# The local mask moves from VectorE's masked minimum into the score bank, by a bfloat16 identity product on TensorE

### What does this kernel compute?

```python
# layer 0 attention: 64 heads, window 128, sinks; then layernorm(x + attention)
# then a stack of DEPTH = 6 local layers, HEADS = 16, DIM_HEAD = 64, WINDOW = 32:
def local_attention(q, k, v):
    ...
    mask = (it < jb) | (it > jb + w) | (jb == -1)
    sim = jnp.einsum('bhwie,bhwje->bhwij', bq, bk2) * QK_SCALE      # 8.0
    sim = jnp.where(mask, -jnp.finfo(sim.dtype).max, sim)
    attn = jax.nn.softmax(sim, -1)
    out = jnp.einsum('bhwij,bhwje->bhwie', attn, bv2)
    return out.reshape(b, h, n, d)

def attn_layer(x, Wqkv, qs, ksc, Wo):
    q, k, v = ...                       # x @ Wqkv, by heads
    q = l2norm(q) * qs
    k = l2norm(k) * ksc
    q = q * cos * scale + rotate_half(q) * sin * scale
    k = k * cos * inv + rotate_half(k) * sin * inv
    out = local_attention(q, k, v)
    return out.transpose(0, 2, 1, 3).reshape(b, n, INNER) @ Wo

for i in range(DEPTH):
    x = attn_layer(shift_tokens(x), Wqkv[i], q_scale[i], k_scale[i], Wo[i]) + x
    x = ffn_layer(shift_tokens(x), ln_g[i], ln_b[i], W1[i], b1[i], W2[i], b2[i]) + x
```

### Which lines change?

For the local layers the mask is no longer added by VectorE. A bfloat16 identity and a bfloat16 copy of the mask, doubled for the two heads, are made once at the start. TensorE's score product stays open in its bank and a second product, identity times mask, is added into the same columns. VectorE takes one maximum for each of the two heads in one reduction from the bank and makes the bias from it with a small product, -max x row scale. ScalarE takes the exponential from the bank, with the row scale (q_scale, now +8/norm) as its scale. The scores' bank is therefore free only once the exponential has read it: TensorE's scores, and GpSimd's writes of q_scale, now wait for the exponentials (`exped`) where they waited for the masking (`masked`). The first phase computes as before.

```diff
@@ -67,9 +67,10 @@
         x_mid = sb("x_mid", [P, NT, DM])
         ident = sb("ident", [P, P])
         mask_w = sb("mask_w", [P, 384])
-        mask_l = sb("mask_l", [P, 288])
         zero_b = sb("zero_b", [1, 256], BF16)
         neg_half = sb("neg_half", [P, 16])
+        ident_b = sb("ident_b", [P, P], BF16)
+        mask_b = sb("mask_b", [P, 2 * 288], BF16)
 
         UG = 2 * (GP + 1) * P
         G1 = -(-2 * QKV // UG)
@@ -102,9 +103,11 @@
         v_a = v_both[:, 0:TT * KV * VW].rearrange("p (t g d) -> p t g d", t=TT, g=KV)
 
         s_m = sb("s_m", [P, 2, 512])
+        mask_l = s_m[:, 0, 0:288]
         p_e = sb("p_e", [P, 2, 512])
         p_t = sb("p_t", [P, 2, 512])
         row_min = sb("row_min", [P, 2 * LH])
+        row_max = sb("row_max", [P, 2 * LH])
         row_sink = sb("row_sink", [P, 2 * LH])
         row_esink = sb("row_esink", [P, 2 * LH])
         row_den = sb("row_den", [P, 2 * LH])
@@ -143,7 +146,7 @@
         ssum = sb("ssum", [P, 2, HC])
         sfl = sb("sfl", [P, 2, HC])
         rinv = sb("rinv", [P, 2, HC])
-        q_neg = sb("q_neg", [P, TT, LH])
+        q_scale = sb("q_scale", [P, TT, LH])
         v_l = v_both[:, :].rearrange("p (t h d) -> p t h d", t=TT, h=LH)
         qt_l = f_arena[:, 0:LP * S].rearrange("p (q s) -> p q s", s=S)
         kt_l = f_arena[:, LP * S:3 * LP * S].rearrange("p (q e s) -> p q e s", e=2, s=S)
@@ -190,8 +193,9 @@
                 h = H // 2
                 self.H = H
                 self.scores = sig(n + "scores", H, h + 1)
+                self.peak = sig(n + "peak", H)
                 self.masked = sig(n + "masked", 2 * H, 2 * H)
-                self.exped = sig(n + "exped", H, 2)
+                self.exped = sig(n + "exped", H, h + 1)
                 self.transposed = sig(n + "transposed", H, 2)
                 self.pt_even = sig(n + "pt_even", h, 1)
                 self.pt_odd = sig(n + "pt_odd", h, 1)
@@ -377,7 +381,10 @@
                 before(i)
                 h = i + 2
                 if there(h):
-                    pe.wait_ge(a.masked.sem, a.masked.after(it, 2 * (h - 1)))
+                    if a is A:
+                        pe.wait_ge(a.masked.sem, a.masked.after(it, 2 * (h - 1)))
+                    else:
+                        pe.wait_ge(a.exped.sem, a.exped.after(it, h - 1))
                     scores(h).then_inc(a.scores.sem, 1)
                 beside(i)
                 if there(i):
@@ -412,13 +419,22 @@
                                                 start=False, stop=False, skip_group_check=True)
                     last.then_inc(a.y.sem, 1)
 
-        def att_dve(dve, a, it, where, masks, scale, floor, before, beside, sink):
+        def att_dve(dve, a, it, where, masks, scale, floor, before, beside, sink, widths=None):
             steps, there = where
             for i in steps:
                 before(i)
                 h = i + 2
                 if there(h):
                     dve.wait_ge(a.scores.sem, a.scores.after(it, h + 1))
+                if there(h) and not sink:
+                    t, p, w = h % 2, h % a.H // 2, widths[h % 2]
+                    c = slice(2 * (h % a.H), 2 * (h % a.H) + 2)
+                    nc.vector.tensor_reduce(row_max[:, c], bank[B_S[t]][:, 0:2 * w].rearrange("p (e n) -> p e n", e=2),
+                                            AX.X, ALU.max).then_inc(a.peak.sem, 1)
+                    dve.wait_ge(a.peak.sem, a.peak.after(it, h + 1))
+                    nc.vector.scalar_tensor_tensor(row_min[:, c], row_max[:, c], -1.0, q_scale[:, t, 2 * p:2 * p + 2],
+                                                   ALU.mult, ALU.mult).then_inc(a.masked.sem, 2)
+                if there(h) and sink:
                     dve.wait_ge(a.exped.sem, a.exped.after(it, h - 1))
                     settle(dve)
                     t, mask = h % 2, masks[h % 2]
@@ -463,8 +479,13 @@
                     for e, (_, c) in enumerate(halves_of(h % a.H)):
                         act.wait_ge(a.masked.sem, a.masked.after(it, 2 * h + e + 1))
                         o = e * (pad + w) + pad
-                        last = nc.scalar.activation(p_e[:, t, o:o + w], s_m[:, t, e * w:(e + 1) * w], ACT.Exp,
-                                                    bias=row_min[:, c:c + 1], scale=-1.0)
+                        if sink:
+                            last = nc.scalar.activation(p_e[:, t, o:o + w], s_m[:, t, e * w:(e + 1) * w], ACT.Exp,
+                                                        bias=row_min[:, c:c + 1], scale=-1.0)
+                        else:
+                            head = h % a.H // 2 * 2 + e
+                            last = nc.scalar.activation(p_e[:, t, o:o + w], bank[B_S[t]][:, e * w:(e + 1) * w], ACT.Exp,
+                                                        bias=row_min[:, c:c + 1], scale=q_scale[:, t, head:head + 1])
                     last.then_inc(a.exped.sem, 1)
                 beside(i)
                 if there(i) and (i % 2 == 1 or not sink):
@@ -641,6 +662,11 @@
                                     pattern=[[1, P]], channel_multiplier=-1).then_inc(const_ready.sem, 1)
             nc.gpsimd.affine_select(out=mask_l[:, P:288], in_=mask_l[:, P:288], compare_op=ALU.is_ge, fill=NEG, base=LOCAL,
                                     pattern=[[-1, 160]], channel_multiplier=1).then_inc(const_ready.sem, 1)
+            pool.wait_ge(const_ready.sem, 13)
+            nc.gpsimd.tensor_copy(ident_b[:, :], ident[:, :])
+            for e in range(2):
+                nc.gpsimd.tensor_copy(mask_b[:, e * P:(e + 1) * P], mask_l[:, 0:P])
+                nc.gpsimd.tensor_copy(mask_b[:, 2 * P + e * 160:2 * P + (e + 1) * 160], mask_l[:, P:288]).then_inc(const_ready.sem, 1)
             pool.wait_ge(ld_small.sem, N_SMALL)
             nc.gpsimd.tensor_scalar(sink_n[:, :], sink_b[:, :], -1.0, 0.0, ALU.mult, ALU.add).then_inc(const_ready.sem, 1)
             pool.wait_ge(ld_x.sem, 16)
@@ -698,9 +724,9 @@
                 if kind == 0:
                     if c == 0:
 
-                        pool.wait_ge(B.masked.sem, B.masked.after(it, 0 if z else -LH))
+                        pool.wait_ge(B.exped.sem, B.exped.after(it, 0 if z else -HC))
                         settle(pool)
-                    nc.gpsimd.tensor_scalar(q_neg[:, t, z * HC:(z + 1) * HC], rinv[:, buf, :], -8.0, 0.0,
+                    nc.gpsimd.tensor_scalar(q_scale[:, t, z * HC:(z + 1) * HC], rinv[:, buf, :], 8.0, 0.0,
                                             ALU.mult, ALU.add).then_inc(lp_out.sem, 1)
                 else:
                     pool.wait_ge(lp_rot.sem, lp_rot.after(hs, c + 1))
@@ -769,10 +795,10 @@
 
         @block.scalar
         def _(act):
-            act.sem_inc(A.exped.sem, 2)
+            act.sem_inc(A.exped.sem, A.exped.prime)
             act.sem_inc(A.pt_even.sem, 1)
             act.sem_inc(A.o_sb.sem, 1)
-            act.sem_inc(B.exped.sem, 2)
+            act.sem_inc(B.exped.sem, B.exped.prime)
             act.sem_inc(B.pt_even.sem, 1)
             act.sem_inc(B.o_sb.sem, 1)
             act.sem_inc(B.pt_odd.sem, 1)
@@ -983,7 +1009,7 @@
             dve.wait_ge(split_hi.sem, KV + 2)
             nc.vector.tensor_tensor(wv_lo[:, :], kv_raw[:, KW:], wv_hi[:, :].bitcast(F32), ALU.subtract).then_inc(split_lo.sem, 1)
             dve.wait_ge(ld_small.sem, N_SMALL)
-            dve.wait_ge(const_ready.sem, 14)
+            dve.wait_ge(const_ready.sem, 16)
             with dve.Fori(0, NB) as b:
                 dve.wait_ge(xt_hi_done.sem, xt_hi_done.after(b, 1))
                 nc.vector.tensor_tensor(xt_lo[:, 0:S], bank[0][:, 0:S], xt_hi[:, 0:S].bitcast(F32),
@@ -1168,9 +1194,8 @@
                         if place == "end" and s in W_LO_AT:
                             split_qkv(l + 1, W_LO_AT.index(s))
 
-                    att_dve(dve, B, it, span(B, first, last), (mask_l[:, 0:P], mask_l[:, P:288]),
-                            lambda t, h: q_neg[:, t, h:h + 1],
-                            lambda h: 3.0e38, nothing, side, False)
+                    att_dve(dve, B, it, span(B, first, last), None,
+                            None, None, nothing, side, False, (P, P + LOCAL))
 
             shift_x(0)
             for z, n, c4 in FIRST:
@@ -1230,7 +1255,7 @@
             pe.sem_inc(lt_ps.sem, 2)
             for g in (f_t3, f_ap, f_yp):
                 pe.sem_inc(g.sem, 1)
-            pe.wait_ge(const_ready.sem, 14)
+            pe.wait_ge(const_ready.sem, 16)
             pe.wait_ge(split_lo.sem, KV + 2)
             pe.wait_ge(pads.sem, 4)
             pe.wait_ge(ld_wo.sem, 16)
@@ -1344,8 +1369,10 @@
                 h %= LH
                 p, t = h // 2, h % 2
                 lo, hi = t * (P - LOCAL), (t + 1) * P
-                return nc.tensor.matmul(bank[B_S[t]][:, 0:2 * (hi - lo)].rearrange("p (e n) -> p e n", e=2),
-                                        qt_l[:, p, t * P:(t + 1) * P], kt_l[:, p, :, lo:hi], start=True, stop=True)
```

(4 more changed lines are left out.)

### What did one profiled run look like?

One profiled execution on the slowest core, in us unless ns is written; L12 is line 12 of the kernel. 1 busy time (PEld: TensorE's weight loads), 2 busy tenths in 40 slices (PEclk: granted clock), 3 DMA queues, 4 the chain that ended last, 5 costly groups with the idle time before them and its releaser, 6 DMA issues.

```text
span 3975.9 us, 96610 instructions
## 1 busy us (share of the span) xinstructions
PE 3525.8 (89%) x24248; PEld 3020.6 (76%) x24248; DVE 2723.7 (69%) x9758; ACT 2768.3 (70%) x6685; POOL 1806.1 (45%) x2086
## 2 busy tenths in 40 slices
PE   7898988989889699999889989998999898999894
PEld 6787877878778577777777777777777777777773
DVE  5666666656566577777777776777777767777773
ACT  5665756657556587777777777777777777777772
POOL 0000000000000276677667766676667666766671
PEclk9999999999999799999999999999999999999997
DMA  2000000000000100000000000000000000000000
GB/s 101 27 36 31 36 31 27 36 31 36 29 29 36 55 1 4 3 10 23 7 4 7 26 7 4 7 26 7 4 3 9 26 5 3 8 26 7 4 4 14
DMA packets 62434, 78.60 MB, mean 20 GB/s; under 512 B 30134, under 2 KB 42036, under 8 KB 60980
## 3 DMA queue, kind: packets, MB, share of 16 engines
q1 hardware_dynamic: 62004, 74.13, 5.4%
HBM read 24.85 MB, written 1.05 MB: 7 GB/s over the span
## 4 chain that ended last, share of the span: by engine, by line
PE 59%; DVE 13%; issue 12%; ACT 10%; POOL 3%; ACTq 1%; DVEq 1%; DMA 1%; SPq 0%; POOLq 0%; PEldq 0%; PEld 0%
PE bank L1294 8%; PE bank L1364 7%; PE bank L1208 7%; PE bank L1347 6%; PE bank L1210 6%; PE bank L411 6%; PE bank L1209 6%; PE bank L1285 4%; PE bank L1355 3%; PE bank L1339 3%; DVE turns L1088 3%; PE bank L403 2%; ACT qk_raw L858 2%; DVE ssum L1093 2%; ACT f_arena L879 2%
## 5 line engine op out<-in xcount | busy, mean ns | idle before, releaser
L466 ACT ACTIVATE p_e<-s_m,row_min 128x128 f32<-128x128 f32 (+2 forms) x2560 | 955.9, 424 | 47.5 <-issue 19.4
L427 DVE CUSTOM_DVE_ANT_0 s_m<-bank,mask_l,q_neg 128x128 f32<-128x128 f32 (+1 forms) x1536 | 500.4, 362 | 332.2 <-PE bank L1347 321.1
L695 POOL TENSOR_TENSOR rinv<-sfl,neg_half 128x8 f32<-128x8 f32 x384 | 687.6, 1791 | 0.0
L1364 PE MATMUL bank<-v_both,p_t 128*128 128x65 f32 x4608 | 619.4, 271 | 69.1 <-DVE o_n L452 68.8
L1364 PEld LDWEIGHTS bank<-v_both,p_t 128*128 128x128 f32 x4608 | 585.5, 195 | 92.8 <-issue 89.6
L475 ACT ACTIVATE p_t<-bank 128x256 f32<-128x256 f32 (+2 forms) x1024 | 464.0, 453 | 241.4 <-PE bank L1285 177.3
L496 POOL TENSOR_TENSOR row_sink<-row_min,rows_b 128x4 f32<-128x4 f32 x256 | 51.0, 199 | 1190.8 <-DVE row_min L427 1190.8
L1347 PE MATMUL bank<-f_arena 128*128 128x256 f32 (+1 forms) x1536 | 513.6, 417 | 43.6 <-ACT f_arena L879 32.5
L693 POOL TENSOR_TENSOR r_s<-turns 128x512 f32<-128x512 f32 x384 | 527.9, 1375 | 30.7
L1084 DVE TENSOR_TENSOR turns<-qk_raw,cos_s 128x512 f32<-128x512 f32 x384 | 309.2, 805 | 281.1 <-ACT qk_raw L858 279.7
L1088 DVE TENSOR_TENSOR turns<-qk_raw,sin_s 128x256 f32<-128x256 f32 x768 | 428.7, 598 | 0.0
(11 more groups left out here) (154 smaller groups left out, 7808.1 us busy)
## 6 DMA issues: line engine op xcount, KB each, us to landing
w_stage<-wr_arena SPq DMA_DIRECT2D x40, 384.0 KB, 2.6
raw<-in_wqkv SPq DMA_DIRECT2D x7, 1536.0 KB, 6.0
w_stage<-wr_arena SPq DMA_DIRECT2D x40, 256.0 KB, 2.3
w_stage<-wg_arena SPq DMA_DIRECT2D x24, 384.0 KB, 2.6
w_stage<-wg_arena SPq DMA_DIRECT2D x24, 256.0 KB, 2.3
wo_l<-in_wo_l SPq DMA_DIRECT2D x12, 256.0 KB, 2.8
f_in<-x_cur SPq DMA_DIRECT2D x24, 128.0 KB
f_in<-x_cur SPq DMA_DIRECT2D x24, 127.0 KB
```

Of the source, the lines that this page charges most:

```text
L427: nc.vector.tensor_tensor_reduce(out=s_m[:, t, e * w:(e + 1) * w], in0=bank[B_S[t]][:, e * w:(e + 1) * w], in1=mask, scale=scale(t, head), ...
L466: last = nc.scalar.activation(p_e[:, t, o:o + w], s_m[:, t, e * w:(e + 1) * w], ACT.Exp, bias=row_min[:, c:c + 1], scale=-1.0)
L695: nc.gpsimd.tensor_tensor(rinv[:, buf, :], sfl[:, buf, :], neg_half[:, 0:HC], ALU.pow).then_inc(lp_inv.sem, 1)
L1364: last = nc.tensor.matmul(o_ps(e, t), p_t[:, t, c:c + P], v_l[:, t - k, 2 * p + e, :], start=(k == 0), stop=(k == t))
```

### How fast was the old version?

| | before |
|---|---|
| time, median of 3 runs | 3987.98 us (3983.72 to 3990.81) |
| the profiled execution | 3978.11 us, span 3975.9 us |
| mean granted TensorE clock | 0.965 |
| TensorE (PE) busy, whole span | 3525.8 us, 89% |
| ScalarE (ACT) busy, whole span | 2768.3 us, 70% |
| VectorE (DVE) busy, whole span | 2723.7 us, 69% |
| GpSimd (POOL) busy, whole span | 1806.1 us, 45% |
| local layers, 2200 to 2700 us | PE 454.30, ACT 376.38, DVE 364.19, POOL 340.67 us, granted clock 0.98 |

### What happened to the run time?

Change in run time: +3.5%.

The changed kernel takes 4126.62 us (median of 4 runs, 4121.47 to 4127.69) against 3986.35 us before (4 runs, 3983.72 to 3990.81): a ratio of 1.0348, interval 1.033 to 1.0366, so 140 us slower. The profiled execution has a span of 4125.8 us. The first phase is untouched: the first local score product starts at 1393.6 us before and at 1394.6 us after.

What follows compares the result with a forecast made beforehand. TensorE was taken to set the local layers' pace mostly, with 59% of the chain of waits. 3988 + 75 (mask product) + 7 (held scores), with little given back by VectorE, made about 4068 us, range 4005 to 4115.

Steps and rivals of the forecast that it cites:

- 75 us for the mask product: Local layers, TensorE: 768 added bfloat16 products, 108 us of work, about 30% disappearing where another engine sets the pace.
- 7 us for TensorE's wait behind the Gelu: Scores waiting for the exponential two units back, which holds their bank: 24 places at about 0.3 us each.
- as long as before: VectorE, local layers: reduction 0.4 to 0.5 us, with the small product about 0.65 us, replacing two masked minima; little relief.
- two exponentials of the same size: ScalarE, local layers: it keeps two exponentials of unchanged size; no cost was added to the sum.
- forecast 108: TensorE work added by the mask product in local layers: 0.14 us times 768 unit steps, 108 us.
- 30%: Share of the mask product's 108 us expected to disappear where another engine sets the pace, leaving about 75 us.
- The way to the other side: Wide reduction much cheaper than two masked minima, TensorE's new work fitting into holes: about 3965 us; chance of faster 0.07.

### Why the prediction had the direction right and the size wrong

The change was forecast to cost 82 us, 4068 with a range up to 4115; it cost 140, 4127.

**The main cause.** The loss isn't TensorE's added work by itself: the mask product put alone into the kernel before costs 13.8 us. It is dependence between engines that the change adds. Three of its pieces put together into the kernel before, where VectorE still does its two masked minima, cost 99.5 of the 140 us: the mask product, the waits for the exponentials, and the exponential's scale read from SBUF. The rest comes with VectorE's reduction and small product (-max x row scale) and the exponential's reading from the bank. From the other side, two delays were removed in the changed kernel: the small product held up by GpSimd (36 us) and GpSimd's write of the row scale waiting for the exponentials (39 us), together 66 us (4126.6 to 4060.3). The other 74 us stay even when the mask product is out as well (4060.7 us). They belong to what is left of the change, a longer exponential, TensorE's wait for it and VectorE's reduction; how they are shared among these is open.

**The step that failed.** The forecast was a sum: 75 us for the mask product, 7 us for TensorE's wait behind the Gelu (where ScalarE is busy with the feed-forward part's Gelu and its table loads), and nothing for VectorE ("as long as before"), for ScalarE ("two exponentials of the same size") and for GpSimd's write of the row scale. The terms at nothing are what failed. Measured, they are 36 us for VectorE's held-up product, 27.8 us for the scale operand alone, 39 us for GpSimd's wait, and 45 us more where pieces meet; they overlap and aren't to be added. The product's 75 us was too much by every measurement. So the direction came out right in part by luck: the largest term stood in for costs that the sum didn't have.

**TensorE's product.** Its duration was right: 0.14 us on the chain at 320 columns, 0.11 at 256, some 94 us for 768 of them (forecast 108). What it costs was read wrongly, as a fixed share. Taken out of the changed kernel it gives back 60 us; alone in the kernel before it costs 13.8; taken out once the two delays are removed, it gives nothing. So between 36 and 100% was absorbed, not 30%, by what surrounds it. A part of the reason shows in the clock. With the product alone the granted clock rose from 0.965 to 0.973 in the mean, 62 us less at half clock, which as an estimate is 31 us of full-speed work given back; the other 50 us or so of the absorption are not traced.

**VectorE "as long as before".** The parts were sized well: a reduction of 0.45 us in the mean, a small product of 0.16 us at its median. But this product took 0.33 us in the mean and up to 1.3 us, because both its operands lie in SBUF. Started beside a GpSimd pass of 1.27 us, it ended with that pass, 1.26 us later. With the row maxima kept in the score bank, so that only one operand is in SBUF, all 768 took 158 to 163 ns and the kernel took 36 us less. This cost was missing from the sum. The Trainium skill's page "SBUF — State Buffer", section "Who interferes with whom", says that a VectorE instruction with two SBUF inputs contends with a GpSimd instruction that reads SBUF, and that one with at most one doesn't, outside VectorE's two-port modes; both halves agree with these numbers. Nor were VectorE's masked minima long beside GpSimd before, with their scores in PSUM (at most 386 ns in 1536).

**The waits.** The prediction priced only TensorE's, behind the Gelu, at 7 us. It passed over GpSimd's write of the row scale, which the diff moves from the masking to the exponentials. With all the new waits put alone into the kernel before, the time rose by 12.7 us. By the steps between score products in the traces, the six units of every 32 behind the Gelu paid 2 us of it, since there TensorE had waited for ScalarE anyway, and three other units paid 26. GpSimd's write waited 1.23 us there, so that the pass of 1.28 us behind it fell on a VectorE pass that it had mostly missed before (1.65 us in place of 0.91). The next two VectorE passes are no part of the loss: they took 1.83 us beside GpSimd in the kernel before as well. In the changed kernel it is the small product that is met there (1.26 us), and a second buffer for the row scale alone gave back 39 us, 31 of them in these three units.

**ScalarE "keeps two exponentials of the same size".** Same size, not the same time: 458 and 488 ns against 394 and 424, because the scale became an operand from SBUF. That operand put alone into the kernel before made them 486 and 515 ns and cost 27.8 us, though ScalarE was only 70% busy. The changed kernel's are 28 and 27 ns shorter than these, and they read the bank; that difference was not tested by itself. The Trainium skill's page "ScalarE: Activation LUTs", section "What ACT_TABLE_LOAD costs", puts each per-partition pointer operand at about 93 ns; 92 and 91 ns were measured here.

**The pieces don't add.** Product, waits and scale operand cost 54 us one by one and 99.5 us together, without VectorE's new form. Behind the Gelu they cost 0, 2 and 6 us alone and 29 together: there was slack for each of them, not for all. That is 21 of the 45 us. In the three units with GpSimd's late write they do add up (10, 26 and 4 us alone, 42 together), and where the rest arises is open. With the product out and both delays removed, the changed kernel still loses 28 us behind the Gelu. What the two kernels share are the wait and the longer exponential, so these probably use the slack up there; the pair alone was not run.

**The way to the other side**, VectorE's relief, didn't come: its busy time rose from 2723.7 to 2855.6 us, and with the small products no longer held up it was still 2779.4.

### What carries over to other kernels?

Moving a mask from VectorE to TensorE is not one term but several: look at every operand that changes its kind (a constant becomes a pointer, a bank becomes SBUF) and at every wait that moves to a later event, GpSimd's too. A tiny VectorE operation with two SBUF operands beside a busy GpSimd is priced by GpSimd's pass, not by its own size; leave one operand in PSUM. In a kernel where four engines take turns at the pace, the price of a piece depends on the rest: add it alone, take it out alone, and trust neither number as its share.

### What did the runs show of the hardware that wasn't expected?

- A 128x2 product on VectorE took 160 ns, or up to 1299 ns beside GpSimd; with one of its two operands in PSUM it took 158 to 163 ns in all 768 cases.
- A scale read from SBUF made an exponential 91 to 92 ns longer than a constant one; reading the scores from PSUM instead of SBUF made it 27 to 28 ns shorter.
- With more TensorE work the mean granted clock was higher (0.965 to 0.973 with the mask product alone), and some 94 us of added products, 0.11 and 0.14 us each, cost 13.8.
- After 2.4 us of idle time TensorE's next pair of score products of 320 columns took between 0.81 and 1.44 us in 23 places, 1.07 in the mean, against 0.70 us where it had not been idle. In one of them, with 1.43 us, the granted clock from 3019.5 to 3045 was 0.93 in the mean.
